# A decoder layer on one core: one spread of the token scales instead of two, and the q/k eviction split by block

### Which function is being tuned?

```python
# x (64, 128, 256), 16 heads of 16 features
qkv = jnp.einsum('bse,ef->bsf', inputs, qkv_kernel) + qkv_bias
q, k, v = jnp.split(qkv.reshape(b, heads, s, -1), 3, axis=-1)
qk = jnp.einsum('bhse,bhte->bhst', q, k) * scale
attn = jax.nn.softmax(qk + mask, axis=-1)
out = jnp.einsum('bhst,bhte->bhse', attn, v).reshape(b, s, e)

x = _layernorm(x + attention(x, qkv_kernel, qkv_bias))
x = _layernorm(x + experts_weighted_by_ctx(x, ctx_512, itok, proj_in, proj_out))   # 8 experts, relu
x = _layernorm(x + routed_ffn(x, W_router, W1, b1, Wo, bo, ln_gamma, ln_beta))     # 4 experts, argmax
```

### What was edited?

The tile x_down_r holds the row of 256 scales once, not twice, and one DMA fills it where two did. The multiplication that evicted a bank of two blocks (128x512) becomes two multiplications of one block each (128x256), which read the same row of scales; the second of them raises the semaphore. The counts of the semaphore x_down_spread follow.

```diff
-        x_down_r = sb("x_down_r", [P, DK, T])
+        x_down_r = sb("x_down_r", [P, T])
...
-                            wait(sp, x_down_spread, s * 16 * DK)
+                            wait(sp, x_down_spread, s * 16)
...
-                            for b in range(DK):
-                                sp.dma_start(x_down_r[:, b, :],
-                                             x_down_dram.rearrange("j p -> (j p)").partition_broadcast(P)).then_inc(x_down_spread, 16)
+                            sp.dma_start(x_down_r[:, :],
+                                         x_down_dram.rearrange("j p -> (j p)").partition_broadcast(P)).then_inc(x_down_spread, 16)
...
-                        wait(dve, x_down_spread, (s + 1) * 16 * DK)
+                        wait(dve, x_down_spread, (s + 1) * 16)
...
-                    dve.tensor_tensor(qk32[:, 2 * n:2 * n + 2, :].rearrange("p b (j h t) -> p (b j) h t", j=TILES, h=HEADS),
-                                      small_of(key)[:, :].rearrange("p (b t h) -> p b h t", b=2 * TILES, h=HEADS),
-                                      x_down_r[:, :, :].rearrange("p b (j t h) -> p (b j) h t", j=TILES, h=HEADS),
-                                      ALU.mult).then_inc(qk_scaled, 1)
+                    for b in range(DK):
+                        scaled = dve.tensor_tensor(qk32[:, 2 * n + b, :].rearrange("p (j h t) -> p j h t", j=TILES, h=HEADS),
+                                                   small_of(key)[:, b * T:(b + 1) * T].rearrange("p (j t h) -> p j h t", j=TILES, h=HEADS),
+                                                   x_down_r[:, :].rearrange("p (j t h) -> p j h t", j=TILES, h=HEADS), ALU.mult)
+                    scaled.then_inc(qk_scaled, 1)
```

### What does the profiler show before the change?

How to read it: one execution, slowest core, us unless ns; L and a number is a source line. 1 busy time by engine, 2 the same in 40 slices (tenths; PEclk the granted TensorE clock), 3 DMA queues, 4 the chain that set the end, 5 groups by cost and what they waited for, 6 DMA issues and landing times. The chain is left out here.

```text
span 2309.7 us, 64337 instructions
## 1 busy us (share of the span) xinstructions
PE 2140.4 (93%) x21452; PEld 1925.9 (83%) x21452; DVE 1898.4 (82%) x3800; ACT 1571.3 (68%) x4395; POOL 1301.1 (56%) x1666
## 2 busy tenths in 40 slices
PE   1369999999999999999999999999999949999997
PEld 1259999899989989999989998998988848999996
DVE  3779999888888888888888888887888636888886
ACT  4666777777676767777767777776677427777775
POOL 1245666555555565556556555555555324777777
PEclk9579999999999999999999999999999979999999
DMA  8564556454445545554445554444443014444440
GB/s 248 125 106 88 84 92 160 97 90 84 84 82 86 94 82 90 93 92 83 82 82 89 85 96 89 82 85 79 85 80 56 20 59 170 156 140 141 152 148 24
DMA packets 442362, 228.57 MB, mean 99 GB/s; under 512 B 296046, under 2 KB 418416, under 8 KB 437232
## 3 DMA queue, kind: packets, MB, share of 16 engines
q1 hardware_dynamic: 435792, 209.88, 44.8%
q0 software_dynamic: 6432, 16.92, 2.1%
HBM read 162.31 MB, written 65.20 MB: 98 GB/s over the span
## 5 line engine op out<-in xcount | busy, mean ns | idle before, releaser
L1222 PE MATMUL outp<-weights,hTh 128*128 128x256 f16 x4096 | 740.4, 273 | 1.2 <-issue 1.0
L1207 PE MATMUL hid<-x1Th,weights 128*128 128x256 f16 x4096 | 689.5, 273 | 2.8 <-DVE hTl L1524 1.5
L1222 PE MATMUL outp<-weights,hTl 128*128 128x256 f16 x2048 | 559.2, 273 | 0.1
L1207 PE MATMUL hid<-x1Tl,weights 128*128 128x256 f16 x2048 | 558.8, 273 | 0.0
L1052 ACT ACTIVATE hTh<-hid 128x512 f16<-128x512 f32 x512 | 302.5, 591 | 261.4 <-PE hid L1207 259.4
L1222 PEld LDWEIGHTS outp<-weights,hTh 128*128 128x128 f16 x4096 | 401.0, 98 | 46.8 <-issue 1.7
L1207 PEld LDWEIGHTS hid<-x1Th,weights 128*128 128x128 f16 x4096 | 397.8, 98 | 50.0 <-DVE hTl L1524 3.3
L1524 DVE SCALAR_TENSOR_TENSOR hTl<-hid,hTh 128x512 f16<-128x512 f32 x512 | 346.1, 680 | 69.8 <-ACT hTh L1052 69.8
L1035 ACT ACTIVATE prob<-prob,neg_max 128x128 f32<-128x128 f32 x1024 | 395.6, 393 | 1.0 <-DVE neg_max L1474 0.6
L871 POOL TENSOR_SCALAR gate_of<-tokT 128x128 f32<-128x128 int32 x512 | 274.6, 547 | 50.0 <-issue 22.4
L1539 DVE SCALAR_TENSOR_TENSOR acc<-outp,gate,acc 128x256 f32<-128x256 f32 x448 | 212.8, 476 | 31.2 <-PE outp L1222 26.0
(11 more groups left out here) (191 smaller groups left out, 4527.9 us busy)
## 6 DMA issues: line engine op xcount, KB each, us to landing
qkT<-qk_scratch SPq DMA_DIRECT2D x384, 128.0 KB
weights<-w_pairs SPq DMA_DIRECT2D x35, 1024.0 KB, 4.8
qk_scratch<-parts SPq DMA_DIRECT2D x96, 256.0 KB, 3.1
qkT<-sorted_rows SPq DMA_DIRECT2D x35, 260.0 KB, 4.8
x_sb<-in_x SPq DMA_DIRECT2D x32, 256.0 KB, 6.7
x_down_r<-x_down_scratch SPq DMA_DIRECT2D x64, 128.0 KB, 5.0
v_scratch<-v_tok SPq DMA_DIRECT2D x64, 128.0 KB, 4.1
v_h<-v_scratch SPq DMA_DIRECT2D x64, 128.0 KB
```

The source lines that it names most:

```text
L1207: mm = pe.matmul(hid[n % 2][:, c * T:(c + 1) * T], pin(w, k, first), x1T[v][:, k, :], start=(m == 0), stop=(m == len(terms) - 1))
L1222: mm = pe.matmul(outp[n % 2][:, 0:D], hT[w][:, e % 2, c, j * P:(j + 1) * P], second("pout", v, e * C1 + c), start=(m == 0), stop=(m == len ...
```

### How long did it take before?

| quantity | before |
|---|---|
| median of 3 runs | 2308.56 us (2307.62 to 2308.58) |
| profiled execution, its own time | 2311.47 us |
| its span | 2309.7 us |
| PE busy | 2140.4 us, 93% |
| PEld busy | 1925.9 us, 83% |
| DVE busy | 1898.4 us, 82% |
| ACT busy | 1571.3 us, 68% |
| POOL busy | 1301.1 us, 56% |
| mean granted TensorE clock | 0.967 |

### What was expected?

It took TensorE to bound the steady part, with VectorE's added time hidden in idle time. Fill savings of 1.8 us, 1 to 2 us of longer evictions and up to 1 us from DMA queues left 2307.5 us, between 2301 and 2313.

### Faster or slower?

The kernel now needs 0.58% less time.

The change made the kernel faster by 0.6%: 2296.67 us (median of 5 runs, 2295.45 to 2300.14) for 2308.58 us (median of 5 runs, 2307.62 to 2318.16), a ratio of 0.9942 (95% interval 0.9921 to 0.9963). The profiled execution took 2300.14 us, with a span of 2298.4 us where the kernel before had 2309.7.

A forecast was written before the change was run, and what follows sets the result against it.

The forecast's parts named there:

- in the steady part TensorE sets the pace: Steady part, 900 to 1500 us: TensorE busy 596.70 of 600 us, held by DMA or eviction only fractions of a microsecond.
- the removed DMA traffic: 32 spreads of 128 KB removed: up to 1 us less from DMA queues that are half busy.
- two evictions of half the size: VectorE's pair for one 1017 ns eviction: 1.15 to 1.3 us, 64 times, 10 to 19 us more VectorE time.
- the steady part hides this: Steady part: the added VectorE time falls into its idle time, 75 us in ten steps.
- 1.8 us less for the spreads: In the fill: about 0.6 us less at each of three spreads, 1.8 us.
- 1 to 2 us more for the evictions: In the fill: 0.15 to 0.3 us more at some six evictions, 1 to 2 us.
- The way to a slower kernel that it named: Longer evictions delay TensorE's full clock in the fill or hold a small bank 0.2 us every step: about 2315 us; slower 0.11.

### Why was the prediction wrong?

**The main cause.** The change gained 12 us (2308.58 to 2296.67). The main cause is a wait of GpSimd. In every step of two sequences GpSimd scatters rows to DRAM with two indirect DMAs. In every seventh step it issued the second only after the packets of the first had run, and the change, with one spread of 128 KB less (the DMA that copies the token scales to all partitions), makes these run sooner. In the traces that second scatter came 6.2, 6.9, 6.8 and 8.1 us after the first in steps 3, 10, 17 and 24 (counted from 0) of the kernel before, and 5.1, 5.8, 4.7 and 4.7 us in the kernel after. A turn of the pipeline takes 53.80 us when nothing holds it up. The four turns behind these steps lost 15.46 us over that, and 1.15 us after the change, in one trace of each. What GpSimd waits for is room in the scratch for the descriptors of its DMAs: with 4096 of it for 1024, and nothing else changed, the kernel before took 2294.8 us beside 2309.8, and no second scatter was late. With that room the change gains nothing: 2297.4 us for 2294.8 in one session of timing, 2292.5 for 2291.4 in another.

Step by step:

- **The prediction said that in the steady part TensorE sets the pace and that neither a DMA nor an eviction holds it for more than fractions of a microsecond. Wrong, and the step that failed.** It was read from the mean of one stretch: TensorE busy 596.70 of 600 us from 900 to 1500 us. Of the missing 3.3 us, 2.41 are a single wait, in a turn that lost 3.3 us. The other two lossy turns, with 4.5 and 7.1 us, lie outside that stretch. From 200 to 1700 us TensorE waited 9.4 us in three times for VectorE's PTl, 4.50 us at the longest. Followed back from PTl, over PTh on ScalarE, that longest wait leads to 7.01 us in which ScalarE waited for a scatter to land. So a DMA held TensorE for 2.4 to 4.5 us in three turns of 27. (The stretch also holds eleven turns of 53.80 us, not ten; nothing hangs on that.)
- **It gave the removed DMA traffic up to 1 us, as the queues are half busy. Wrong in size and in kind.** The mean share of 0.50 does not show which transfers meet. The spreads are issued within a microsecond of the first scatter (1562.70 and 1562.59 us in one of the late steps). The first scatter's packets began 3.7 us after its issue before the change and 2.6 us after it (medians over the steps). With one spread for two and the eviction left whole it was 2.6 us too, and the kernel took 2301.2 us beside 2309.8.
- **It had no term in which a small shift pays more than its length.** Here one did: with the small scratch, second scatters 4.0 to 6.2 us behind the first were followed by turns that lost at most 0.8 us, once 1.4 us; 6.5 us by 0.93; 6.8, 6.9, 7.7 and 8.1 us by 3.3, 4.5, 6.2 and 7.1 us. So taking 1 to 3 us off the lateness took nearly the whole loss away. Two things in the traces fit that, though neither was tried alone. From 3.1 to 8.2 us after the first scatter twelve loads of q and k are issued, and a second scatter at 6.8 to 8.1 us comes behind nine to eleven of them; its packets began 6.4 to 6.8 us after its issue. And about 5 us of TensorE's work behind its longest idle time (4.50 us) ran at a granted clock of 0.50, and the turn lost 7.13 us in all.
- **It put two evictions of half the size at 1.15 to 1.3 us. Too high.** One takes 580 ns, but the second starts about 0.50 us after the first, and the pair takes 1.08 us from start to end, for 1.017 us of the whole one. VectorE's time in them grew by 3.8 us (65.1 to 68.9), not by 10 to 19 us. It was right that the steady part hides this: TensorE's waits for them from 200 to 1700 us are 0.7 us in all, for 0.5 before.
- **In the fill it saw 1.8 us less for the spreads and 1 to 2 us more for the evictions. The direction was right for the spreads, the net size too small.** The first wait for a spread fell from 11.16 to 9.62 us, of which only 0.20 us reached the multiplication behind it, as VectorE itself came to the wait 1.34 us later. The fill ended 3.4 us sooner (250.01 for 253.38); which waits in it gave that was not followed, and two traces of one kernel differ there by up to 2.3 us.
- **The way to a slower kernel that it named, 2315 us by a clock that rises later, didn't happen.** From 60 to 120 us the mean clock was 0.57 for 0.50, and no small bank was held in every step: the quiet turn took 53.80 us before and after.

**What was not foreseen on the other side.** With one spread the turns without a late scatter lost more: 10.15 us for 3.73 in the traces of the kernels after and before, and 4 to 10 us for 0.5 to 4 over eleven traces of kernels with one spread and with two. They give back the 3.4 us that the shorter fill gains, and 3 us more. The origin of these stalls is open.

**What stays open besides.** With the eviction split and both spreads kept the kernel took 2305.6 us beside 2309.8 (ratio 0.9983, 0.9968 to 0.9998). In its trace one scatter was 7.7 us late and three were 5.0 to 6.5 us, for four of 6.2 to 8.1 us, so it may have worked through the same wait; one trace of each is too little to show it. The kernel before took 2308.6, 2309.8, 2296.1 and 2299.3 us in four sessions of timing, and the change gained less where that time was lower (7.5 us over 2299.3). What differs between sessions is not known, and the only trace of the kernel before is from the first.

### What carries over to other kernels?

A mean busy share of 99% on the limiting engine does not say that the loop is free of waits, and least of all outside the stretch it was taken from: take the time of each turn of the loop, and look at the turns that differ from the shortest. A stall that comes back every so many turns can point to something that fills up. Here it was a DMA issue of GpSimd with up to 7 us of idle time ahead of it that no semaphore explained, every seventh step. A larger scratch for descriptors (4096 for 1024) removed it from the kernel before, for a gain of 15 us in one session and 7.9 us in another, where the change gained 7.5. When a transfer is removed, ask which other transfer was issued beside it and who waits for that one.

### What did the runs show of the hardware?

- GpSimd's indirect DMA (128 rows) was issued in about 1.0 us, and with 1024 of descriptor scratch every fourteenth of them (the second of steps 3, 10, 17, 24 and 31, counted from 0) came 3.8 to 8.1 us after the one before it; with 4096 the second of a step came 1.4 to 1.6 us after the first in all 32 steps.
- A scatter that was issued amid the loads of q and k landed late: in step 10 of the kernel before, the second was issued at 807.43 us, amid twelve such loads (issued from 803.58 to 809.04), and its packets ran from 813.86 to 816.02. In steps 17 and 24 they began 6.7 and 6.8 us after the issue, in step 3 2.5 us. That the loads are the cause was not tried.
- About 5 us of TensorE's work behind 4.50 us of idle time in the middle of a steady stretch ran at a granted clock of 0.50, and the turn lost 7.13 us, 1.6 times the stall. A stall of 2.51 us, with the lower clock behind it, cost 4.46 us, and one of 2.41 us, with the clock at 1.00 throughout, 3.29 us.
- A strided multiplication from PSUM of 128x512 float32 took 1017 ns and one of 128x256 took 580 ns, where the plain 128x512 took 681 and the plain 128x256 about 476: by these means, 143 ns do not shrink with the columns in the strided one and 271 ns in the pair of plain ones, which are two different instructions. Back to back, two of the strided 128x256 took 1077 ns from the start of the first to the end of the second, so only 60 ns more than the whole one: the mean of one instruction overstates what a pair costs.
